# Starting the zero fill of the expert table and the later weight loads one stage earlier

## The edit

The 16 zero fills move from SyncE at the head of `retention` to ScalarE in `mixing_basis`, behind a wait for the zero tile. The loads of the later stages move from the head of `retention` to the end of the loads in `mixing_basis`, on SyncE; `retention`'s SyncE program only waits for them. `ret_vm` is zeroed by a GpSimd memset and no longer by a ScalarE copy that broadcasts from `c_none`. The bytes moved are the same.

```diff
-def mixing_basis(nc, w, c, start_loads):
+def mixing_basis(nc, w, c, dram, start_loads):
...
-                nc.gpsimd.memset(c["none"][:], 0.0)
+                nc.gpsimd.memset(c["none"][:], 0.0).then_inc(emptied, 1)
                 nc.gpsimd.memset(c["gball"][:, 0:GB, :], 0.0)
...
                 nc.scalar.activation(c["wg1"][:], w["wg1"][:], ACT.Identity, scale=w["rms_w"][:])
+                act.wait_ge(emptied, 1)
+                for k in range(FILLS):
+                    act.dma_start(dram["pairs"].rearrange("(k p n) r -> k p (n r)", k=FILLS, p=128)[k, :, :], c["none"][:]).then_inc(c["filled"], 16)
                 act.wait_ge(folded, 1)
...
-def retention(nc, w, c, dram, start_loads):
+def retention(nc, w, c, dram, landed):
...
             def _(sp):
-                start_loads(sp)
+                landed(sp)
...
+                nc.gpsimd.memset(vm[:], 0.0).then_inc(primed, 2)
                 ch.link(nc.gpsimd.memset(minus_half[:], -0.5))
...
                 act.sem_inc(raw_kept, 1)
-                nc.scalar.copy(vm[:].rearrange("p h b x -> p (h b x)"), c["none"][:, 0:1].to_broadcast([128, 2 * GB * HQ * (D + 8)])).then_inc(primed, 1)
-                act.wait_ge(primed, 1)
+                act.wait_ge(primed, 2)
...
-    def start_mixing(sp):
+    def start_all(sp):
 
         start(sp, "mixing")
         for u in range(GROUPS):
             sp.dma_start(c["x1T"][:, u, :], dram["xT"][u, :, :]).then_inc(c["x_in"][u], 16)
+        start(sp, "experts", "fields", "delta")
         landed(sp, "mixing")
-
-    def start_rest(sp):
-
-        for k in range(FILLS):
-            sp.dma_start(dram["pairs"].rearrange("(k p n) r -> k p (n r)", k=FILLS, p=128)[k, :, :], c["none"][:]).then_inc(c["filled"], 16)
-        start(sp, "experts", "fields", "delta")
-        landed(sp, "experts", "fields")
...
-                    mixing_basis(nc, w, c, start_mixing)
-                    retention(nc, w, c, dram, start_rest)
+                    mixing_basis(nc, w, c, dram, start_all)
+                    retention(nc, w, c, dram, lambda sp: landed(sp, "experts", "fields"))
```

More of the change, by code:

```diff
@@ L258, in mixing_basis @@
         gb_ps = m.ps("gbp", [128, B * NE])
-        gram, folded, gate_rows, gate_bias, scaled_made, cut, inverted, roots, chain, pool_chain = (
-            m.sem(s) for s in ("gram", "folded", "gate_rows", "gate_bias", "scaled", "cut", "inverted", "roots",
+        gram, folded, gate_rows, gate_bias, scaled_made, cut, inverted, roots, emptied, chain, pool_chain = (
+            m.sem(s) for s in ("gram", "folded", "gate_rows", "gate_bias", "scaled", "cut", "inverted", "roots", "emptied",
                                "chain", "pool_chain"))
```

## The computation

```python
def _orthogonalize_mode_to_rank(raw):            # raw: 32 x 64
    gram = raw.T @ raw
    eye = jnp.eye(raw.shape[1], dtype=jnp.float32)
    chol = cholesky(gram + 0.0001 * eye, lower=True)
    inv_chol = solve_triangular(chol, eye, lower=True)
    q = raw @ inv_chol.T
    signs = jnp.sign(jnp.sum(q * raw, axis=0, keepdims=True))
    signs = jnp.where(signs == 0, jnp.ones_like(signs), signs)
    return q * signs
...
def _L0_attn_ref(x, W_q, W_k, W_v, W_o, gn_weight, gn_bias):
    ...
    attn = jnp.einsum('bihd,bjhd->bhij', q, k) * decay[None] / scale
    y = jnp.einsum('bhij,bjhd->bihd', attn, v)
    mean = y.mean(axis=(1, 3), keepdims=True)
    var = y.var(axis=(1, 3), keepdims=True)
    yn = (y - mean) / jnp.sqrt(var + EPS)
    yn = yn.reshape(b, t, dm) * gn_weight + gn_bias
    return yn @ W_o.T

def _L0_cond2_ref(x, genre_embed, rms_w, wg_W, wg_b, gg_W, gg_b, W1, b1, W2, b2, W3, b3):
    ...
    gate = xn @ wg_W + wg_b + (genre_embed @ gg_W + gg_b)
    gate_w = jax.nn.softmax(gate, axis=-1)
    topk_w, topk_i = jax.lax.top_k(gate_w, TOP_K)      # 2 of 8 experts
    ...
x = x + _L0_attn_ref(_L0_cond_ref(x, ...), ...)
x = x + _L0_ffn_ref(_L0_cond2_ref(x, ...), ...)
```

## The kernel as it stood

| what | before |
|---|---|
| median of three runs | 2105.75 us (2104.49 to 2106.59) |
| profiled execution | 2104.49 us, span 2102.4 us, granted clock 0.913 |
| last VectorE instruction of `mixing_basis` (L336) begins | 73.87 us |
| 7.80 to 72.00 us (`mixing_basis`): VectorE busy, DMA share, GB/s | 54.17 us, 0.15, 43 |
| zero tile `c_none` written by GpSimd (L275), 128x2064 | from 9.07 us, 1.81 us |
| eight loads of `c_x1T` issued by SyncE | from 17.47 us, in 3.96 us |
| group normalization (L590) of groups 0, 1, 2, 3 begins | 116.24, 133.97, 152.03, 173.52 us |
| last indirect store of `retention` issued | 309.43 us |
| span: PE, DVE, ACT, POOL busy | 82%, 61%, 51%, 42% |

### Its profile

How to read it: one execution, slowest core, us unless ns; L and a number is a source line. 1 busy time by engine, 2 the same in 40 slices (tenths; PEclk the granted TensorE clock), 3 DMA queues, 4 the chain that set the end, 5 groups by cost and what they waited for, 6 DMA issues and landing times. The chain is left out here.

```text
span 2102.4 us, 37364 instructions
## 1 busy us (share of the span) xinstructions
PE 1727.7 (82%) x12033; PEld 1239.6 (59%) x12033; DVE 1279.2 (61%) x3346; ACT 1067.5 (51%) x3158; POOL 874.1 (42%) x1095
## 2 busy tenths in 40 slices
PE   0498718994279948999959899999999999899877
PEld 0144417893278935656548677777776777555533
DVE  7687734545435457778748566656656566556556
ACT  0243303441133407888734566666666666666643
POOL 0035564565735622433427765060606060622233
PEclk9997759995589968999979999999999999999999
DMA  2560014323122250000023221212121212110001
GB/s 60 235 243 20 23 40 112 100 71 114 52 60 67 64 190 31 21 30 25 25 62 83 69 60 49 56 47 56 46 57 47 56 46 56 56 48 28 25 12 40
DMA packets 155793, 135.77 MB, mean 65 GB/s; under 512 B 88037, under 2 KB 128166, under 8 KB 153446
## 3 DMA queue, kind: packets, MB, share of 16 engines
q1 hardware_dynamic: 146534, 114.93, 18.5%
q0 software_dynamic: 9088, 18.70, 2.8%
HBM read 77.02 MB, written 56.54 MB: 64 GB/s over the span
## 5 line engine op out<-in xcount | busy, mean ns | idle before, releaser
L2650 DVE TENSOR_TENSOR delta_sv<-delta_sv,delta_zp 32x256 f32<-32x256 f32 x384 | 161.3, 420 | 167.1 <-PE delta_zp L2291 160.7
L792 POOL DMA_INDIRECT y<-moe_y,moe_aim x156 | 177.1, 1135 | 159.8 <-DVE moe_y L1285 67.9
L2563 POOL TENSOR_TENSOR delta_dd<-delta_ll,delta_minus 128x1024 f32<-128x1024 f32 (+1 forms) x9 | 24.8, 2751 | 381.2 <-DMA delta_ll<-lanes 381.1
L1745 ACT ACTIVATE field_p<-field_sp,field_nm 128x128 f32<-128x128 f32 x512 | 179.9, 408 | 1.8 <-DVE field_nm L1829 1.7
L2570 POOL TENSOR_TENSOR delta_dd<-delta_dd,delta_prod 128x30 f32<-128x30 f32 (+11 forms) x270 | 150.7, 558 | 21.2
L2568 POOL TENSOR_TENSOR delta_prod<-delta_ll,delta_dd 128x30 f32<-128x30 f32 (+11 forms) x270 | 140.4, 520 | 21.2
L2291 PE MATMUL delta_zp<-delta_sv,delta_ct 128*32 128x128 f32 x1536 | 121.9, 280 | 19.9 <-DVE delta_sv L2650 12.5
L2259 PE MATMUL delta_xp<-delta_la,delta_di 128*128 128x256 f32 x512 | 121.7, 392 | 12.7 <-DMA delta_di<-inverses 6.6
L1745 ACT ACTIVATION_READ_ACCUMULATOR field_p<-field_sp,field_nm 128x1 f32 x512 | 127.5, 249 | 0.0
L2259 PEld LDWEIGHTS delta_xp<-delta_la,delta_di 128*128 128x128 f32 x512 | 97.6, 195 | 37.4 <-issue 25.1
L2291 PEld LDWEIGHTS delta_zp<-delta_sv,delta_ct 128*32 128x32 f32 x1536 | 70.0, 109 | 84.0 <-DVE delta_sv L2650 50.8
(11 more groups left out here) (560 smaller groups left out, 4564.3 us busy)
## 6 DMA issues: line engine op xcount, KB each, us to landing
delta_al<-alpha SPq DMA_DIRECT2D x33, 512.0 KB, 4.2
pairs<-c_none SPq DMA_DIRECT2D x16, 1032.0 KB, 15.6
moe_xg<-pairs SPq DMA_DIRECT2D x78, 129.0 KB, 2.2
moe_yt<-y SPq DMA_DIRECT2D x16, 512.0 KB, 4.4
w_E<-in_E_dram SPq DMA_DIRECT2D x1, 4624.0 KB, 37.0
w_E<-in_E_dram SPq DMA_DIRECT2D x8, 578.0 KB, 4.1
lanes<-delta_la SPq DMA_DIRECT2D x128, 32.0 KB, 1.7
delta_di<-inverses SPq DMA_DIRECT2D x64, 64.0 KB, 2.3
```

The costliest lines, as they stand in the source:

```text
L792: nc.gpsimd.indirect_dma_start(results, bass.IndirectOffsetOnAxis(ap=aim[:, t % AR, j:j + 1], axis=0), y[:, t % YS, j, :], None).then_inc( ...
L1745: last = nc.scalar.activation(p[:, slot, h, :], s_ps[i][:, k, :], ACT.Exp, bias=nm[:, slot, h:h + 1], accum_out=zs[:, slot, h:h + 1])
L2650: nc.vector.tensor_tensor(sv[rows, two, :], sv[rows, two, :], z_ps[2 * pair // HH][rows, at, :], ALU.subtract).then_inc(s["z_kept"], 1)
```

## Expected

The prediction took VectorE's serial chain to bound the basis stage and the groups' pipeline to bound retention, neither a transfer. Its terms summed to 0 us, giving 2105.5 us, 2099 to 2112 us in 8 cases of 10.

## On the chip

The edit cost 0.53% of the run time.

The changed kernel takes 2115.23 us (median of five runs, 2112.72 to 2120.88) against 2105.75 us (median of five runs, 2103.02 to 2106.59). The ratio is 1.0053, 95% interval 1.0036 to 1.0069: slower by about 10 us.

A forecast was written before the change was run, and what follows sets the result against it.

The forecast's parts named there:

- The gain: Retention: earlier fills and loads remove no wait, full queue slows nothing visible, ScalarE's copy precedes idle time; sum 0 us.
- the time at which the issue streams would be through: Basis stage: both issue streams through between 60 and 72 us, close to VectorE's last instruction at 73.87 us.
- the start of SyncE's later loads: Basis stage: SyncE's stream of later loads begins at 21.4 us, with 45 us of issuing.
- the strongest way to slower: Basis-end barrier: shared DMA engines hold SyncE until about 81 us, delaying all by 7 us, to 2113 us; slower 0.19.
- the less likely case: Whole kernel: slower, chance 0.19, against 0.66 for within 0.2%.
- the zeroing of the tile from ScalarE to GpSimd: Head of retention: GpSimd memset of about 3.8 us ends where ScalarE's copy did, 4 us ahead of use; no gain.
- The way to faster: Behind 160 us: less activity beside matmuls keeps the clock at 2.4 GHz longer, some 8 us; faster 0.15.

## Looking back

### Why the prediction was wrong

- **The gain was rightly put at zero.** The prediction said that the fills and loads were already in time and that full DMA queues slowed nothing in retention. With the fills and the 4.7 MB expert load early but both delays taken out, the kernel took 2106.37 us, 1.0005 of the one before (0.9987 to 1.0022), and the groups kept their 17.7 us.
- **The step that failed was the time at which the issue streams would be through, and in it the start of SyncE's later loads.** The prediction let SyncE begin the loads of the later stages at 21.4 us, where its earlier issues ended in the kernel before, gave them 45 us, and put both streams through between 60 and 72 us, ahead of the 74 us at which VectorE ends the basis stage. The later loads themselves took only 36.6 us, but they began at 43.52 us: the issues ahead of them ran beside the fills, and the eight x loads alone took 17.28 us instead of 3.96 us. So SyncE was through at 80.12 us (ScalarE with the fills at 29.33 us).
- **This is the main cause of the slowdown.** The barrier of all engines at the end of the basis stage waited for SyncE, and the next stage, retention, began at 81.06 us and not 74.84 us, 6.2 us late. With the loads of the later sets put back into retention it began at 74.84 us again, and the kernel took 2107.38 us in place of 2115.23 us (1.0012, 0.9992 to 1.0033, against 1.0053, 1.0036 to 1.0069), though the basis stage still moved 380 GB/s. With the fills put back instead, and the tile zeroed on ScalarE, SyncE was through with the same loads at 44.94 us, retention began at 74.86 us and the kernel took 2105.93 us. The prediction gave this delay as the strongest way to slower, with SyncE held until about 81 us and 2113 us as the time, but only as the less likely case.
- **What could have warned.** The trace of before has 28.26 MB moved up to 150 us, nearly all of it now due around the basis stage. At the 419 GB/s of a full queue that is 67 us; counted from 11 us it ends at 78 us, an estimate, behind VectorE's 74 us. It is a warning and not the cause, since the barrier waits for the issues and not for the bytes: with the later loads put back, SyncE was through at 46.43 us with 9.6 of the 24.8 MB moved up to the barrier still to go. The Trainium skill says in "DMA: Bandwidth & Descriptors", Issuing engines are not separate DMA queues, that DMAs of all issuers run on the same 16 DMA engines and that a second issuer only saves the time of starting them. This trace agrees: with the transfers of both queues under way, from 15 to 50 us, they moved 419 GB/s, the same as one queue before. It also says that the time of starting a DMA is usually small beside the DMA itself. For one x load the trace agrees, with 2.2 us of issuing (17.28 / 8) against 25.1 us to landing; it was the sum of many such issues that held the barrier.
- **The second miss: the memset was not free.** The prediction moved the zeroing of the tile from ScalarE to GpSimd at equal length (3.8 us estimated, 3.73 us measured) and looked only at who needs the tile. It did not look at what else runs beside it. VectorE's copy of 128x8 elements took 2.99 us instead of 0.16 us, up to the end of the memset, and it stands ahead of the first projection on VectorE, which came 1.94 us later for it (VectorE had waited 1.05 us for TensorE there before, which hides part of the 2.83 us). Written as a maximum of the same operand with itself, it took 0.15 us beside the same memset, and the first masked queries came 1.94 us earlier; with the zeroing on ScalarE the copy took 0.16 us. The Trainium skill, "SBUF — State Buffer", Who interferes with whom, states that VectorE and GpSimd share a pair of ports under an exclusive lock, that a copy in a two-port mode and a GpSimd operation block each other fully, and that a two-input operation does not collide with a GpSimd operation that only writes. The trace agrees with what these rules say of the times, with 2.99 us for the copy and 0.15 us for the maximum; that this copy ran in a two-port mode is not shown by any row. A VectorE memset beside the same GpSimd memset took 0.48 us, as long as in the kernel before.
- **The sum.** 6.22 + 1.94 = 8.16 us at the first masked queries, 8.6 us when the experts begin, 9.3 us at the end of the span. Taken out one at a time, the kernel stood at 1.0029 (with the barrier's delay left; 1.0041 in the kernel with the maximum, which leaves the same delay) and at 1.0012 (with the copy's delay left, which that interval does not tell from zero); 0.0041 together against 0.0053 (0.0036 to 0.0069) measured for both. The rest, about 1 us in the trace, is not assigned; it is smaller than the scatter between executions (2101.33 to 2115.24 us in 31 of the kernel before).
- **A dip of the clock at the head of retention.** TensorE fell to its lower level for some microseconds at 112 to 120 us, and the first group normalization came 10.3 us late and not 8.2 us; by the last one the distance was 8.6 us. The same kind of dip stood in a kernel with neither delay, and the first normalization was 1.6 us late there. It stood in all three profiled kernels with the memset on GpSimd and in one of the four without, one execution each, so a link with the memset is neither shown nor excluded.
- **The clock gave nothing back.** The way to faster that the prediction named, less activity beside the matmuls and a longer stretch at 2.4 GHz behind 160 us, did not show: the mean granted clock was 0.73 from 160 to 280 us before, and 0.73 in the same stretch 8 us later after the change. From 92 to 125 us, where the DMA traffic fell from 419 to 1 GB/s, it was 0.90 against 1.00.

### What to carry to other kernels

Moving transfers earlier pays only if an instruction waits for them or is slowed by them, which was not so here, and it can cost when the engine that issues them takes part in a barrier: compare the bytes that must pass, divided by the rate of the full queue, with the length of the stage as a warning, and count every issue of that engine, those in front too, at its length beside the other queue's transfers (1.2 us beside the fills here, not 0.43 us). Either part of the move fits here; all of it does not, so the loads that nobody needs soon should be issued behind the barrier. When an operation moves to GpSimd, look at which VectorE copies run beside it, not only at who reads its result.

### What the runs showed of the hardware

- A small load whose issue on SyncE took 0.43 us took 1.2 to 1.3 us while the 1 MB zero fills of ScalarE's queue were under way. Full DMA engines alone did not do it: with the fills moved out of the stage, issues took 0.34 to 0.59 us at 428 GB/s.
- The longest single issue, of w_WqT, took 6.80 us after the change but also 8.81 us before it and 5.13 us with no fills in the stage, so most of it does not come from the other queue.
- Sixteen fills took 18.46 us to issue on ScalarE and 18.55 us on SyncE.
- With one queue or with two under way, the DMA engines moved the same 419 GB/s.
- A full set of DMA engines (0.99 busy, 388 GB/s) did not slow a chain of some 300 small VectorE instructions: 54.17 us busy before, 54.19 us after, ending at the same place within 0.02 us.
- A VectorE copy of 1,024 elements was held for the whole rest of a GpSimd memset, 2.99 us in place of 0.16 us, in each of the two profiled kernels that had both; a maximum over the same elements, and memsets of VectorE, ran beside it at their usual length.
